# Rounded halves of x and of two more weight chunks, with loads, placements and warm-up rearranged

### What is the reference?

```python
qkv = x @ w_qkv.T + b_qkv                       # x: (8, 256, 128), 16 heads of 8
scores = q @ k.T / sqrt(8) + mask               # mask: |i - j| <= 8, else -inf
ctx = softmax(scores) @ v
x1 = layernorm(x + ctx @ w_out.T + b_out)
W1 = einsum('k,kir,kro->io', softmax(logits1), fc1_A, fc1_B)   # (128, 512)
W2 = einsum('k,kir,kro->io', softmax(logits2), fc2_A, fc2_B)   # (512, 128)
out = layernorm(x1 + gelu(x1 @ W1) @ W2)
```

### What does the change do?

Chunks 10 and 11 join those that are multiplied from rounded halves. The projections of sequences 3 to 7 and the values of sequences 2 to 7 are computed from halves of x and of their weights too, made by ScalarE and GpSimd. The load of `late` (output weights, identity, bias) moves from ScalarE's queue to a place behind chunk 2, and the loads of x move between chunks. The first chunks are scaled one by one. Two placements of sequence 0's values move behind the exponentials, and GpSimd's normalisation of x1 of sequence 0 moves between two chunks. The warm-up matmuls read a constant and are seven in place of eight.

```diff
-WARM = 8
+WARM = 7
-SPLIT_PAIRS = [i for i in range(7, PAIRS) if i % 2]
+SPLIT = [c for c in range(10, 2 * CH) if c % 4 >= 2]
+EARLY = [10, 11]
+X_SPLIT = [3, 2, 4, 5, 6, 7]
...
-        warm_in = sb("warm_in", [P, 512], BF16)
+        warm_in = nc.const_aps.tensor(1.0, (P, 512), BF16)
...
+        def split_in(b, early):
+            return [k for k, c in enumerate(SPLIT) if (c in EARLY) == early and c // 4 == (b + 1 if early else b + 2)]
...
             load_chunk(2)
+            sp.dma_start(late_sb[:, :], late).then_inc(late_loaded, 16)
+            load_chunk(3)
             load_xr(0)
-            for c in range(3, 2 * CH):
+            for c in range(4, 2 * CH):
                 load_chunk(c)
-                if c % 4 == 0 and c // 4 + 2 < B:
-                    load_xT(c // 4 + 2)
-                if c % 4 == 3 and c // 4 + 1 < B:
-                    load_xr(c // 4 + 1)
+                if c % 2 == 0 and 3 <= c // 2 + 1 < B:
+                    load_xT(c // 2 + 1)
+                if c % 4 == 1:
+                    load_xr(c // 4)
...
+                if b >= 3:
+                    pe.wait_ge(w_low, 1)
+                    pe.wait_ge(x_low, X_SPLIT.index(b) + 1)
+                    xh, xl = xTh[:, b, HALO:HALO + S], xTl[:, b, HALO:HALO + S]
+                    for n, o in enumerate((q_ps(b), k_ps(b))):
+                        pe.matmul(o, wqkh[:, n, :], xh, start=True, stop=False)
+                        pe.matmul(o, wqkh[:, n, :], xl, start=False, stop=False)
+                        pe.matmul(o, wqkl[:, n, :], xh, start=False, stop=True).then_inc(qk_ready, 1)
+                    return
...
+                if b >= 2:
+                    pe.wait_ge(w_low, 2)
+                    pe.wait_ge(x_low, X_SPLIT.index(b) + 1)
+                    pe.matmul(v, wvh[:, :], keys(xTh), start=True, stop=False)
+                    pe.matmul(v, wvh[:, :], keys(xTl), start=False, stop=False)
+                    pe.matmul(v, wvl[:, :], keys(xTh), start=False, stop=True).then_inc(v_ready, 1)
...
-                pe.wait_ge(qk_placed, (NQ + 1) * (b + 1))
...
                               skip_group_check=True)
+                pe.wait_ge(qk_placed, (NQ + 1) * (b + 1))
...
-            act.dma_start(late_sb[:, :], late).then_inc(late_loaded, 16)
...
+            def round_x(b):
+                act.wait_ge(xT_loaded[b], 16)
+                act.wait_ge(xT_cleared, 2)
+                act.activation(xTh[:, b, :], xT[:, b, :], ACT.Copy).then_inc(x_high, 1)
...
+            act.activation(wqkh[:, :, :], wqkT[:, :, :], ACT.Copy).then_inc(w_high, 1)
+            act.wait_ge(v_masks_loaded, 16)
+            act.activation(wvh[:, :], wvT, ACT.Copy).then_inc(w_high, 1)
             act.wait_ge(vx_cleared, 2)
-            place_v(0)
+            place_v(0, (0, 1))
...
             for b in range(-1, B - 1):
+                for k in split_in(b, True):
+                    round_chunk(k)
+                if b == 0:
+                    round_x(3)
+                    round_x(2)
+                if b == 1:
+                    round_x(4)
...
                 exponentials(b + 1, 0)
+                if b == 1:
+                    round_x(5)
+                    round_x(6)
+                    round_x(7)
...
                 for k in halves[0:1]:
                     round_chunk(k)
+                if b == -1:
+                    place_v(0, (2,))
                 exponentials(b + 1, 1)
+                if b == -1:
+                    place_v(0, (3,))
+                if b == 1:
+                    place_v(b + 1)
                 for k in halves[1:]:
                     round_chunk(k)
...
-                if b >= 0:
+                if b >= 0 and b != 1:
                     place_v(b + 1)
...
+            def split_x(b):
+                pool.wait_ge(x_high, X_SPLIT.index(b) + 1)
+                pool.tensor_tensor(xTl[:, b, :], xT[:, b, :], xTh[:, b, :], ALU.subtract).then_inc(x_low, 1)
...
             pool.wait_ge(wcol_made, 1)
-            scale_pair(0)
-            scale_pair(1)
+            scale_chunks(0, 1)
+            scale_chunks(1, 1)
+            scale_chunks(2, 1)
+            scale_chunks(3, 1)
+            pool.wait_ge(w_high, 1)
+            pool.tensor_tensor(wqkl[:, :, :], wqkT[:, :, :], wqkh[:, :, :], ALU.subtract).then_inc(w_low, 1)
+            pool.wait_ge(w_high, 2)
+            pool.tensor_tensor(wvl[:, :], wvT, wvh[:, :], ALU.subtract).then_inc(w_low, 1)
             pool.wait_ge(rowb_made, 1)
             bias_x(0)
-            scale_pair(2)
-            scale_pair(3)
+            split_x(3)
+            scale_chunks(4, PAIR)
+            split_x(2)
+            scale_chunks(6, PAIR)
             pool.wait_ge(consts_made, 2)
             for b in range(B):
+                for k in split_in(b, True):
+                    split_chunk(k)
+                if b == 1:
+                    split_x(4)
                 if b + 1 < B:
                     bias_x(b + 1)
-                for i in (2 * b + 4, 2 * b + 5):
-                    if i < PAIRS:
-                        scale_pair(i)
-                for k, c in enumerate(split):
-                    if c // 4 == b + 2:
-                        split_chunk(k)
-                if b >= 1:
+                for c in range(4 * b + 8, min(4 * b + 12, 2 * CH), PAIR):
+                    if b <= 1:
+                        scale_chunks(c, 1)
+                        scale_chunks(c + 1, 1)
+                        if b == 1:
+                            split_x(5 if c % 4 == 0 else 6)
+                    else:
+                        scale_chunks(c, PAIR)
+                halves = split_in(b, False)
+                for k in halves[0:1]:
+                    split_chunk(k)
+                if b == 1:
+                    split_x(7)
+                    normalise_z(b - 1)
+                for k in halves[1:]:
+                    split_chunk(k)
+                if b >= 2:
                     normalise_z(b - 1)
```

More of the change, by code:

```diff
@@ L89, in block_kernel @@
         xT = sb("xT", [P, B, XW])
+        xTh = sb("xTh", [P, B, XW], F32R)
+        xTl = sb("xTl", [P, B, XW], F32R)
+        wqkh = sb("wqkh", [P, 2, D], F32R)
+        wqkl = sb("wqkl", [P, 2, D], F32R)
+        wvh = sb("wvh", [P, D], F32R)
+        wvl = sb("wvl", [P, D], F32R)
         qx = sb("qx", [P, BLOCKS, NQ, QB])
@@ L181, in block_kernel @@
         stored = [sem(f"stored{n}") for n in range(2)]
-        warm_made = sem("warm_made")
         warmed = sem("warmed")
@@ L226, in block_kernel @@
         x1T_split = sem("x1T_split")
+        x_high = sem("x_high")
+        x_low = sem("x_low")
+        w_high = sem("w_high")
+        w_low = sem("w_low")
         wide_high = sem("wide_high")
@@ L258, in chunk_in @@
             eng.wait_ge(chunk_loaded[c % UNDER_WAY], 16 * (c // UNDER_WAY + 1))
-        split = [c for i in SPLIT_PAIRS for c in range(i * PAIR, (i + 1) * PAIR)]
+        def split_in(b, early):
+            return [k for k, c in enumerate(SPLIT) if (c in EARLY) == early and c // 4 == (b + 1 if early else b + 2)]
         @block.sync
@@ L342, in values, with keys @@
                     pe.wait_ge(v_turned, b)
-                pe.matmul(windows(ps[:, 5, :], V_STEP, KW + WIN, KW), wvT, windows(xT[:, b, :], 2 * QB, QB, KW),
-                          start=True, stop=True).then_inc(v_ready, 1)
+                v = windows(ps[:, 5, :], V_STEP, KW + WIN, KW)
+                def keys(x):
+                    return windows(x[:, b, :], 2 * QB, QB, KW)
+                if b >= 2:
[5 more added lines that the diff above has]
+                else:
+                    pe.matmul(v, wvT, keys(xT), start=True, stop=True).then_inc(v_ready, 1)
             def scores(b):
@@ L349, in scores @@
                     pe.wait_ge(masks_made, 4)
+                    pe.wait_ge(q0_placed, NQ)
                     pe.wait_ge(kx_cleared, 1)
@@ L352, in scores @@
                     pe.wait_ge(shifted, 2 * b)
-                pe.wait_ge(qk_placed, (NQ + 1) * (b + 1))
-                if b == 0:
-                    pe.wait_ge(q0_placed, NQ)
                 for j in range(NQ):
@@ L415, in compose @@
                         pe.wait_ge(w1_split, 1)
-                    if c in split:
-                        k = split.index(c)
+                    if c in SPLIT:
+                        k = SPLIT.index(c)
                         n = k % HALVES
@@ L425, in compose @@
                     else:
-                        i = c // PAIR
-                        pe.wait_ge(nar_scaled, i + 1)
+                        pe.wait_ge(nar_scaled, c + 1)
                         mm = pe.matmul(w_ps, parts[:, c % RING, 0:D], parts[:, c % RING, D:], start=start, stop=stop,
@@ L454, in ff_tile @@
                                  start=(i == 0), stop=(i == FI - 1))
-            pe.wait_ge(warm_made, 1)
             for n in range(WARM):
@@ L546, in _ @@
             act.dma_start(xT[:, 0, HALO:HALO + S], xt[:, 0, :]).then_inc(xT_loaded[0], 16)
```

(39 more changed lines are left out.)

### What did one profiled run look like?

How to read it: one execution, slowest core, us unless ns; L and a number is a source line. 1 busy time by engine, 2 the same in 40 slices (tenths; PEclk the granted TensorE clock), 3 DMA queues, 4 the chain that set the end, 5 groups by cost and what they waited for, 6 DMA issues and landing times.

```text
span 109.0 us, 4059 instructions
## 1 busy us (share of the span) xinstructions
PE 102.8 (94%) x1674; PEld 77.5 (71%) x1674; DVE 84.7 (78%) x199; ACT 75.7 (69%) x144; POOL 62.2 (57%) x102
## 2 busy tenths in 40 slices
PE   5999999999999999999999999999899999999940
PEld 2567583776668679488588777678678999898930
DVE  3295989947997999999999899999667267547281
ACT  3169959747699989989989989547992270805350
POOL 8772245242299789868959959920625720300980
PEclk9999999999999999999999999999999999999997
DMA  2899999887897888982000000000000001220033
GB/s 66 260 304 342 329 231 329 236 295 265 233 301 228 280 277 254 291 278 83 0 6 0 0 6 6 0 6 0 0 6 0 0 3 40 62 69 27 0 96 96
DMA packets 10673, 14.46 MB, mean 133 GB/s; under 512 B 1056, under 2 KB 6560, under 8 KB 10656
## 3 DMA queue, kind: packets, MB, share of 16 engines
q1 hardware_dynamic: 10096, 13.75, 40.1%
q10 hardware_dynamic: 560, 0.46, 1.4%
HBM read 13.16 MB, written 1.05 MB: 130 GB/s over the span
## 4 chain that ended last, share of the span: by engine, by line
PE 70%; DVE 12%; POOL 6%; issue 6%; ACT 3%; POOLq 1%
PE ps L429 15%; PE ps L447 10%; PE ps L363 9%; PE ps L387 5%; PE ps L398 4%; PE ps L344 4%; PE ps L458 3%; PE ps L334 3%; ACT vx L576 2%; DVE top L718 2%; PE ps L333 2%; PE ps L441 2%; PE ps L442 2%; PE ps L440 2%; PE ps L453 2%
## 5 line engine op out<-in xcount | busy, mean ns | idle before, releaser
L576 ACT ACTIVATE vx<-v_sb 32x512 f32<-32x512 f32 x32 | 21.3, 665 | 1.5 <-DVE v_sb L681 0.8
L429 PE MATMUL ps<-parts 128*128 128x512 f32 x44 | 21.7, 608 | 0.0
L718 DVE TENSOR_REDUCE top<-ps 128x16 f32<-128x768 f32 x16 | 15.1, 944 | 4.2 <-PE ps L363 4.1
L583 ACT ACTIVATE pr<-pr 128x768 f32<-128x768 f32 x16 | 13.5, 852 | 5.3 <-DVE pr L720 5.3
L887 POOL TENSOR_TENSOR widl<-parts,widh 128x512 fp32r<-128x512 f32 x10 | 12.8, 1284 | 6.0 <-ACT widh L591 6.0
L880 POOL TENSOR_TENSOR parts<-parts,wcol 128x256 f32<-128x256 f32 x16 | 9.7, 614 | 11.5 <-DMA parts<-in_weights 10.5
L563 ACT ACTIVATE qx<-ps,bqm,small_sb 128x256 f32<-128x256 f32 x28 | 13.5, 563 | 3.7 <-PE ps L363 3.6
L720 DVE TENSOR_TENSOR pr<-ps,top 128x768 f32<-128x768 f32 x16 | 15.3, 958 | 0.5
L363 PEld LDWEIGHTS ps<-kx,qx 32*128 32x128 f32 x512 | 15.4, 187 | 0.0
L603 ACT ACTIVATE hT<-ps 128x512 f32<-128x512 f32 x16 | 8.9, 601 | 9.2 <-PE ps L442 7.2
L726 DVE STREAM_TRANSPOSE pT<-pr 128x768 f32<-128x768 f32 x16 | 15.0, 944 | 0.4 <-ACT pr L583 0.4
(11 more groups left out here) (98 smaller groups left out, 185.3 us busy)
## 6 DMA issues: line engine op xcount, KB each, us to landing
parts<-in_weights SPq DMA_DIRECT2D x32, 320.0 KB, 4.1
xr<-in_x SPq DMA_DIRECT2D x8, 128.0 KB, 3.9
xT<-in_x_t SPq DMA_DIRECT2D x7, 128.0 KB, 4.4
out<-yo SPq DMA_DIRECT2D x3, 256.0 KB, 2.3
v_masks_sb<-in_v_masks SPq DMA_DIRECT2D x1, 200.0 KB, 3.7
late_sb<-in_late ACTq DMA_DIRECT2D x1, 192.0 KB, 3.6
wqkT<-in_w_qk_t SPq DMA_DIRECT2D x1, 128.0 KB, 3.2
xT<-in_x_t ACTq DMA_DIRECT2D x1, 128.0 KB, 3.4
```

The costliest lines, as they stand in the source:

```text
L429: mm = pe.matmul(w_ps, parts[:, c % RING, 0:D], parts[:, c % RING, D:], start=start, stop=stop, skip_group_check=True)
L576: act.activation(vx[r, b % 2, :, :, :, u, 0:HD].rearrange("p i w j d -> p (i w) j d"), v_sb[r, :, :].rearrange("p m (j d) -> p m j d", j=N ...
L583: act.activation(p, p, ACT.Exp).then_inc(exp_done, 1)
L718: dve.tensor_reduce(t3, s4, AX.X, ALU.max).then_inc(max_found, 1)
```

### How long did it take before?

| what | value |
|---|---|
| median of 3 runs | 111.36 us (110.98 to 112.01) |
| the profiled execution: time, span | 110.87 us, 109.0 us |
| busy in the span | PE 102.8 (94%), DVE 84.7 (78%), ACT 75.7 (69%), POOL 62.2 (57%) us |
| chain that ended last | PE 70%, DVE 12%, POOL 6%, issue 6%, ACT 3% |
| wide part of a chunk rounded by ScalarE (L591), each | 623 ns |
| rest of a wide part subtracted by GpSimd (L887), each | 1284 ns |
| GpSimd waiting for chunks by DMA (L880) | 10.5 us, 6 times |
| granted TensorE clock, mean | 0.994 |

### What was predicted before the run?

From 35 to 70 us three engines hold the loop, VectorE first; gains come before 35 us. Some 1.8 us saved, less 0.8 for added work, gives 1.0 us less: 110.3 us, between 108.8 and 111.7.

### What happened to the run time?

The kernel now needs 1.3% more time.

The kernel after takes 113.06 us (median, 112.58 to 114.31) beside 111.55 us of the kernel before: a ratio of 1.013, 95% interval 1.0066 to 1.0194. It is slower by 1.3%, outside the range that was given. Executions with a lower granted clock, or more than 1.5% above the fastest of their kernel, are left out of all ratios here, and where the traced execution was such a one, mainly the passes ahead of the fall of the clock are read.

A forecast was written before the change was run, and what follows sets the result against it.

The forecast's parts named there:

- 1.8 us saved ahead of 35 us: Before 35 us, where VectorE waits for TensorE's scores: chunks, halves of x, placements and first loads together save some 1.8 us.
- the 0.8 us taken off for this work: Taken off the saving for added ScalarE and GpSimd work; about half of 1 us at GpSimd's scaling of chunks 4 and 5.
- The way to the other side: Before 35 us, ScalarE and GpSimd work delays exponentials and x1, VectorE waits: 112.3 us; slower by over 1% had chance 0.14.
- Its sums of 12 us on ScalarE and 14 on GpSimd: Work of the two engines in the pass before 35 us, some 12 and 14 us against a pass of 9.
- The early gain: Ahead of 35 us: scores of sequence 1 start about 1 us sooner through moved placements, first loads perhaps 0.2 us sooner.
- the moved placements: Two of four placements of sequence 0's values (four take 2.74 us) move back; scores 1 can start about 1 us sooner.
- the first loads: At the start: the later load of the late weights may bring them in 0.2 us sooner.
- The savings on TensorE: Halves of x save about 0.1 us per projection and set of values, 1.1 in all; chunks 10 and 11 save 0.3.
- where VectorE is full: Loop from 35 to 70 us, VectorE busy 6.86 of 7 us between 42 and 49: TensorE savings there mostly worth nothing.

### Why was the prediction wrong?

The forecast was a gain of 1.0 us: 1.8 us saved ahead of 35 us, less 0.8 us for the added work of ScalarE and GpSimd. The kernel lost 1.5 us (113.06 beside 111.55, ratio 1.013).

**The main cause: making the halves of x on ScalarE and GpSimd.** With everything as in the changed kernel, but halves made for one sequence only and used for all, the ratio to the kernel before was 0.9965; with all halves made and none used it was 1.0147. So the products on TensorE cost nothing that is seen, and the roundings and subtractions of the five other sequences cost about (1.013 - 0.9965) x 111.5 = 1.8 us, give or take 0.8 us by the two intervals. The traces, one of each kernel, agree: without those halves the two steps of the loop between sequences 2 and 4 are 1.95 us shorter.

**How off-path work reached the path.** The engine that holds the loop, VectorE, got no work. But ScalarE works in the order of its program, and an exponential that VectorE awaits (begun at 31.26 us) stands behind the rounding of weight chunk 14 (begun at 30.52); that rounding needs the chunk scaled by GpSimd. GpSimd had four subtractions of x and the splits of chunks 10 and 11 to do, two of the four and both splits ahead of that scaling, and was busy for 10.3 us without a gap. Chunk 14's rounding began 1.25 us later than the 29.27 us of before, which is 5.94 us behind VectorE's first maximum of sequence 2 in place of 4.14, and VectorE waited 1.28 us for the exponential, and 0.53 us in the next pass.

This path is read from the traces; no run changed only the order. The halves of x are not alone on it. With none of them made, VectorE still waited 0.91 us for that exponential in the traced execution, in which chunk 11 was scaled at 24.19 us (23.58 in the changed kernel, 22.51 before) and its split stood ahead as well; with chunks 10 and 11 multiplied in full precision and all halves made, it did not wait for it. The change also moves the placement of sequence 2's values ahead of the rounding of chunk 15, which then starts at 34.74 us in place of 30.73; what that costs was not run.

**The step that failed is the 0.8 us taken off for this work.** About 0.5 of it was for the one place where TensorE waits for GpSimd's scaling (chunks 4 and 5). That place was read rightly: two matmuls there start 0.97 us apart where a step is 0.43, so that 0.54 us is lost, and in the kernel before they follow without a break. That left some 0.3 us for all the rest of the added work, where the runs show about 1.8 us for the halves of five sequences alone. In the pass around 30 us busy time had left GpSimd about half a pass free, but this free time was of no use, since the work was put ahead of what ScalarE waits for. The way to the other side that the prediction named, late exponentials in a loop that gives nothing back, is what happened, at 113.1 us where 112.3 was named. Its sums of 12 us on ScalarE and 14 on GpSimd against a pass of 9 were too high: from sequence 2 to 3 the two were busy 8.18 and 9.54 of 9.62 us. The delay came from the order of work that still fitted into the pass.

**The early gain was there, but not from where it was expected.** Scores of sequence 0 reached VectorE 0.94 us sooner, those of sequence 1 1.13 us. Most of the lead is thus there before the moved placements can act. Part of it is the first loads: TensorE's first weight load of the projections, which waits for them, started at 3.79 us in place of 4.26, 0.47 us sooner where 0.2 was forecast. The rest goes with the first projections (their four matmuls took 0.82 us in place of 1.00); whether the warm-up did that was not run. This part is not steady: in two of six traces of kernels with this start the four matmuls took 1.19 us, and the lead at sequence 0 was 0.2 and 0.3 us. By sequence 1, where the moved placements can act, the lead had grown by 0.2 us, not by 1 us. Sooner scores could bring little there, since in the kernel before VectorE did not wait for the scores of sequence 1; its first maximum came straight behind its own transpose:

```profile
14.99 0.96 DVE L726 STREAM_TRANSPOSE pT<-pr 128x768 f32<-128x768 f32 x1
15.87 0.92 DVE L718 TENSOR_REDUCE top<-ps 128x16 f32<-128x768 f32 x1
```

The savings on TensorE were sized about rightly (0.14 us for each projection of q and k, forecast 0.1) and, as forecast, brought nothing where VectorE is full.

**Why even without the halves so little was gained.** With no halves of x at all the ratio was 0.9976, 0.3 us in place of a lead of 1 us. The changed kernel also loses 2 us in the one step from sequence 4 to 5, which took 10.65 us in place of 8.69, and two things meet there. One is a stop of TensorE for which the profile shows no wait, 1.19 us from start to start, ahead of the scores of sequence 5; VectorE then waits 2.03 us. The version with one sequence's halves has a stop of 1.2 us at the same place. With chunks 10 and 11 in full precision the trace has no such stop, and the step took 9.52 us, 1.13 us less. With the last eight weight loads left out the changed kernel went to 1.0023 and the kernel before to 0.9966, so up to some 0.8 us may hang on this stop. That is a second cost, likely, not shown: the intervals overlap too much. The other is a wait of TensorE for ScalarE. Ahead of the transposes of x1 it stood idle for 0.93 us and went on at 47.59 us, 0.11 us after ScalarE had placed k (47.00 to 47.48), which the program makes it wait for. ScalarE began that placement 2.98 us behind the first maximum of sequence 4, 2.06 before. This wait is in the trace without the stop too, where VectorE still waited 0.91 us for the scores of sequence 5; no run took it out alone.

### What carries over to other kernels?

Before giving an idle engine new work, write down its order of instructions in the pass concerned, with durations, and look for what another engine awaits in the middle of it: the busy share says how much fits in a pass, not how late the awaited instruction comes. Trace each such wait through engines that run in order (here GpSimd to ScalarE to VectorE), and when the new work ahead of the awaited instruction is longer than the time that was free there, take the delay as the likeliest case, even if the pass as a whole still has room. In an experiment, making a thing and using it can be taken apart: make it and don't use it, or make one and use it many times.

### What did the runs show of the hardware?

TensorE's two stops in the kernel after lie 1,024 recorded instructions of TensorE (weight loads, matmuls and waits) apart, at its 704th and 1,728th. The kernels with one sequence's halves, with none and with unused ones stop at the 1,728th too, though it is another instruction in some of them: between two score matmuls at 51.7 us with the halves unused. A place that goes by the count rather than by the program speaks for instructions that come late; the trace has 13 packets of the instruction queue of 16 KB each, one of them from 22.99 to 24.00 us, 1.3 us ahead of TensorE's going on. All eight traces have 13 such packets, for some 3,400 to 3,460 recorded instructions of TensorE, which is about one in 256; no other engine has more than 231. In steps of 256 from TensorE's 448th instruction on there are 12 places in each trace, the 704th and 1,728th among them. With packets and places both counted in order of time, in none of these 96 places did TensorE go on less than 1.27 us after the end of the packet that belongs to it, and at the five stops of 0.68 us and more in such a place it went on 1.27 to 1.45 us after. So these are, as nearly as the traces tell, waits for instructions; the profile doesn't name a packet's receiver. The matmuls around a stop have nothing to wait for:

```profile
51.16 0.54 PE L401 MATMUL ps<-kx,qx 32*128 32x48 f32 x11
52.57 1.77 PE L401 MATMUL ps<-kx,qx 32*128 32x48 f32 x53 [0.88 <-issue]
```

(halves made and unused, timeline of TensorE). The Trainium skill, "Runtime: NRT & Kernel Launch", section "Instruction fetch mechanics", says that an engine's instructions are refilled in blocks of 256 (16 KiB), at a cost that is mostly hidden. The packet size and the distance of four blocks agree; that it is hidden does not hold for the 1.07 and 1.19 us of these two stops, if they are what they look like.
